# Graph attention with a dense mask: an ordering wait of GpSimd dropped, and shared semaphores split in two

## The diff under test

GpSimd's subtraction no longer waits until the two last heads of the tile before have been masked: it follows the making of `off` at once. The one counter `leaky_done` becomes two, one for each buffer `fo[:, s]`; `mask` waits for the count of each of the three chunks in place of the last one. Before a unit's first chunk is written, VectorE waits for the last use of all three transpose banks in place of one, and `reciprocals` waits for the exponentials of both heads in place of the second.

```diff
--- before.py
+++ after.py
@@ -471,13 +471,13 @@
         tp = ph.ps("tp", [P, TB, 512])
         po = ph.ps("po", [P, 512])
 
-        rows_done, off_done, adj_done, fo_done, spread, f1s_done = (
-            ph.sems(f"{n}0 {n}1") for n in "rows_done off_done adj_done fo_done spread f1s_done".split())
+        rows_done, off_done, adj_done, fo_done, leaky_done, spread, f1s_done = (
+            ph.sems(f"{n}0 {n}1") for n in "rows_done off_done adj_done fo_done leaky_done spread f1s_done".split())
         masked, neg_max, exp_done = (
             ph.sems(" ".join(f"{n}{h}" for h in range(H))) for n in "masked neg_max exp_done".split())
         turned, copied = (ph.sems(" ".join(f"{n}{k}" for k in range(TB))) for n in ("turned", "copied"))
-        leaky_done, heads_in, ot_done, back, den_ok, rec_done, heads_out = ph.sems(
-            "leaky_done heads_in ot_done back den_ok rec_done heads_out")
+        heads_in, ot_done, back, den_ok, rec_done, heads_out = ph.sems(
+            "heads_in ot_done back den_ok rec_done heads_out")
         block = ph.block()
         parts = 4
 
@@ -494,11 +494,6 @@
             i, b, h = unit
             k = (b * H + h) * NC + c
             return k % 2, i * (H * NC) + (k // 2 + 1)
-
-        def leaky_count(unit, c):
-
-            i, b, h = unit
-            return i * (2 * H * NC) + ((b * H + h) * NC + c + 1)
 
         def uses(unit, g):
 
@@ -551,8 +546,6 @@
                 for k in range(parts):
                     cols = slice(k * N // parts, (k + 1) * N // parts)
                     pool.wait_ge(off_done[b], i * parts + (k + 1))
-                    if k % (parts // 2) == 0:
-                        pool.wait_ge(masked[H - 2 + k // (parts // 2)], i * 2 + b)
                     pool.nop(nofuse=True)
                     pool.tensor_tensor(adj[:, b, cols], adj[:, b, cols], off[:, b, cols],
                                        ALU.subtract).then_inc(adj_done[b], 1)
@@ -620,17 +613,21 @@
                 c0, cn = CHUNKS[c]
                 s, number = chunk(unit, c)
                 if c == 0 and unit.later(-LB):
-                    dve.wait_ge(turned[BANKS[NG - 1]], uses(unit.later(-LB), NG - 1))
+                    for g in range(NG - TB, NG):
+                        dve.wait_ge(turned[BANKS[g]], uses(unit.later(-LB), g))
+
                 dve.wait_ge(fo_done[s], number)
                 dve.nop(nofuse=True)
                 dve.scalar_tensor_tensor(lg[:, unit.turn, c0:c0 + cn], f1s[:, h, c0:c0 + cn], F2S[:, bass.ds(i * 2 + b, 1), h],
-                                         fo[:, s, 0:cn], ALU.add, ALU.max).then_inc(leaky_done, 1)
+                                         fo[:, s, 0:cn], ALU.add, ALU.max).then_inc(leaky_done[s], 1)
 
             def mask(unit):
                 i, b, h = unit
                 if h == 0:
                     dve.wait_ge(adj_done[b], i * parts + parts)
-                dve.wait_ge(leaky_done, leaky_count(unit, NC - 1))
+                for c in range(NC):
+                    s, number = chunk(unit, c)
+                    dve.wait_ge(leaky_done[s], number)
                 dve.nop(nofuse=True)
                 dve.tensor_tensor_reduce(lg[:, unit.turn, :], lg[:, unit.turn, :], adj[:, b, :], 1.0, FLOOR, ALU.mult, ALU.max,
                                          mx[:, h, 0:1]).then_inc(masked[h], 1)
@@ -640,7 +637,8 @@
             def reciprocals(unit):
 
                 two = slice(unit[2], unit[2] + 2)
-                dve.wait_ge(exp_done[unit[2] + 1], tiles(unit))
+                for h in (unit[2], unit[2] + 1):
+                    dve.wait_ge(exp_done[h], tiles(unit))
                 dve.tensor_scalar(rec[:, 0, two], den[:, two], 1e-30, None, ALU.max).then_inc(den_ok, 1)
                 dve.wait_ge(den_ok, pairs(unit))
                 if unit.later(-H):
@@ -710,8 +708,8 @@
                 if h == 0 and c == 0:
                     pe.wait_ge(off_done[b], i * parts + parts)
                     pe.wait_ge(rows_done[b], i * H + H)
-                if some(leaky_count(unit, c) - 2):
-                    pe.wait_ge(leaky_done, leaky_count(unit, c) - 2)
+                if some(number - 1):
+                    pe.wait_ge(leaky_done[s], number - 1)
                 spans = [(n0, min(512, cn - n0)) for n0 in range(0, cn, 512)]
                 for n0, nn in spans:
                     pe.matmul(fo[:, s, n0:n0 + nn], IDB[:, :], off[:, b, c0 + n0:c0 + n0 + nn], start=True, stop=False)
@@ -773,7 +771,7 @@
                     if n >= first + 2:
                         pe.wait_ge(f1s_done[n % 2], n // 2)
                     elif first:
-                        pe.wait_ge(leaky_done, NC + n % 2 + 2)
+                        pe.wait_ge(leaky_done[n % 2], NC)
                     c0, cn = CHUNKS[n % NC]
                     for n0 in range(0, cn, 512):
                         nn = min(512, cn - n0)
```

## What the kernel has to compute

```python
logits = f1[:, None, :] + f2[:, :, None]          # per head: 2708 x 2708
w = jax.nn.leaky_relu(logits, 0.2)
masked = w * adj_mat
mask = adj_mat != 0.0
neg = jnp.where(mask, masked, -jnp.inf)
m = jnp.max(neg, axis=2, keepdims=True)
e = jnp.where(mask, jnp.exp(neg - m), 0.0)
attn = e / jnp.sum(e, axis=2, keepdims=True)
out = jnp.einsum('hnm,hmo->hno', attn, support)
```

## The kernel as it stood

| | us |
|---|---|
| median of 3 runs | 2718.63 |
| lowest and highest | 2717.6, 2719.07 |
| the profiled execution, its time | 2717.6 |
| its span | 2715.9 |

### Its profile

The page is one execution under the profiler, slowest core; times in us unless marked ns, Lnnn a source line. Parts: engine busy times, 40 slices in busy tenths (PEclk is TensorE's granted clock), DMA queues, the critical chain, the costliest instruction groups (busy, mean ns, idle before and its releaser), DMA issues. The chain is left out here.

```text
span 2715.9 us, 59651 instructions
## 1 busy us (share of the span) xinstructions
PE 2481.9 (91%) x20186; PEld 2029.7 (75%) x20187; DVE 2011.5 (74%) x4258; ACT 1614.1 (59%) x3050; POOL 1426.9 (53%) x1747
## 2 busy tenths in 40 slices
PE   6799999999975999097999999999689999999999
PEld 5377777777764998075777777777578888888888
DVE  5899989899945443787777777777667777777776
ACT  1577777777730332244666666666467777777775
POOL 6366666666451554432111122111388888888886
PEclk9799999999976999598999999999899999999999
DMA  2011111111054222301111111110000000000001
GB/s 99 21 43 49 56 43 43 43 63 43 22 197 148 70 72 62 126 16 35 55 41 41 41 41 41 45 58 21 7 1 0 0 0 0 0 0 0 0 0 41
DMA packets 43885, 114.26 MB, mean 42 GB/s; under 512 B 5621, under 2 KB 29918, under 8 KB 37982
## 3 DMA queue, kind: packets, MB, share of 16 engines
q1 hardware_dynamic: 38174, 97.16, 10.2%
q0 software_dynamic: 5568, 15.21, 1.8%
HBM read 99.21 MB, written 13.15 MB: 41 GB/s over the span
## 5 line engine op out<-in xcount | busy, mean ns | idle before, releaser
L2145 PE MATMUL f_pm<-f_wl,f_yt 128*128 128x256 f32 x2640 | 625.6, 380 | 0.0
L2145 PEld LDWEIGHTS f_pm<-f_wl,f_yt 128*128 128x128 f32 x2640 | 477.2, 191 | 51.6
L1089 POOL TENSOR_TENSOR ADJ<-ADJ,a_off 128x2708 f32<-128x2708 f32 x22 | 131.2, 5962 | 543.1 <-DVE ADJ L1168 543.1
L118 POOL TENSOR_SCALAR f_yy<-f_th,f_rs 128x255 f32<-128x255 f32 x660 | 367.5, 573 | 21.8 <-POOL f_rs L113 21.8
L526 ACT COPY a_wt<-a_tp 128x512 f32<-128x512 f32 x528 | 256.9, 566 | 155.3 <-PE a_tp L732 155.3
L1995 DVE SCALAR_TENSOR_TENSOR f_gg<-f_th,f_pm 128x512 f32<-128x512 f32 x319 | 219.0, 687 | 171.4 <-ACT f_th L2089 170.3
L549 POOL TENSOR_SCALAR a_off<-ADJ 128x677 bf16<-128x677 f32 x84 | 278.3, 3334 | 78.3 <-DMA ADJ<-in_adj 63.7
L626 DVE SCALAR_TENSOR_TENSOR a_lg<-a_f1s,F2S,a_fo 128x1024 f32<-128x1024 f32 (+1 forms) x264 | 294.5, 1152 | 30.8 <-issue 17.1
L1148 DVE CUSTOM_DVE_ANT_0 a_sc<-a_qk,ADJ 128x1024 f32<-128x1024 f32 (+1 forms) x264 | 288.3, 1093 | 30.4 <-PE a_qk L1246 30.4
L2089 ACT ACTIVATE f_th<-f_pm 128x512 f32<-128x512 f32 x319 | 190.5, 597 | 199.7 <-PE f_pm L2145 199.7
L1112 ACT ACTIVATE a_sc<-a_sc,a_mx 128x1024 f32<-128x1024 f32 (+1 forms) x264 | 277.7, 1052 | 45.3 <-DVE a_mx L1153 45.3
(11 more groups left out here) (295 smaller groups left out, 4572.0 us busy)
## 6 DMA issues: line engine op xcount, KB each, us to landing
ADJ<-in_adj SPq DMA_DIRECT2D x44, 1354.0 KB, 5.8
W<-in_L_ffn_w SPq DMA_DIRECT2D x32, 512.0 KB, 9.8
m_got<-YD SPq DMA_DIRECT2D x6, 768.0 KB, 10.4
out<-X SPq DMA_DIRECT2D x21, 128.0 KB
X<-in_x SPq DMA_DIRECT2D x3, 768.0 KB, 9.9
XD<-XF SPq DMA_DIRECT2D x3, 768.0 KB
m_b<-in_L_ffn_b SPq DMA_DIRECT2D x1, 2048.0 KB, 8.4
m_rows<-XD,SLOT POOLq DMA_INDIRECT x58, 2.8
```

The costliest lines, as they stand in the source:

```text
L118: return eng.tensor_scalar(out, x, rs[:, 0, bass.ds(t, 1)], rs[:, 1, bass.ds(t, 1)], ALU.mult, ALU.add)
L2145: mm = pe.matmul(out, yt[:, g, r, k, :], wl[:, k, :], start=(k == 0), stop=(k == KD - 1))
```

## Timing with the edit

Change in run time: +0.69%.

The changed kernel took 2739.38 us (2734.53 to 2740.8, 4 runs) beside 2718.3 us of the kernel before (2717.6 to 2719.07, 4 runs). The ratio is 1.0069, with a 95% interval from 1.0056 to 1.0084: slower by 0.6 to 0.8%, about 19 us by the ratio and 21 us by the medians. Nine executions of it are on record, and they fall into two groups: five took 2733.8 to 2735.5 us and four 2739.1 to 2740.8 us. The profiled one took 2733.8 us, with a span of 2732.0 us, 16.1 us over the span before.

The account below looks back on a forecast made before the run. The prediction took TensorE to bound the stage, busy 197.2 of 200 us. With no gain from earlier subtractions and added waits inside VectorE's slack, the sum was 0, giving 2719 us, range 2713 to 2732.

Parts of the forecast that it names:

- the sum on the critical path: Over the whole change: no busy work added or removed, so 0 on the path, give or take a few us.
- Four were to take 5.8 us: GpSimd's four subtractions, 1.46 us each, would end near 537.3 us instead of some 12 us later.
- The evidence offered: Three leaky chunks on VectorE took 3.46 us beside a subtraction and 3.35 us beside the making of `off`.
- The slack: VectorE, busy 181.3 of 200 us from 400 to 600 us, has about 0.7 us free per 7.4 us unit.
- The way to be slower: Masks stretch by the whole 3 us overlap per tile; 21 tiles cost 1 to 2 us each; slower by over 0.2%: 0.26.
- An earlier end of the subtractions: Gains nothing: the last two end at 514.85 us, and the first mask needing them starts at 516.87 us.
- The next `off`: Its start on GpSimd doesn't move: it waits for the tile's load, which the last mask releases as before.
- VectorE's added waits: About five more per unit, nearly all on things long done; up to 0.2 us, inside the 0.7 us slack.

## Looking back

### Why the prediction was wrong

The forecast was 2719 us, within 2713 to 2732, with no difference as the likeliest; the kernel took 2739.4 us.

**The main cause.** GpSimd's subtraction, no longer held back until the last masks of the tile before, runs while VectorE masks. Both read operands from SBUF, and they exclude each other: a mask that starts inside a subtraction waits until that instruction is nearly over, and a subtraction that is issued inside a mask waits for the mask. The masks went from 262.0 to 284.8 us in all, 22.8 us, in bursts of up to 1.28 us. While GpSimd subtracts for one tile, VectorE masks the third and fourth heads of the tile before; 20.2 us of the stretch fell on the third head and 1.9 us on the fourth. TensorE, which bounds this stage, waited 22.0 instead of 6.8 us for the leaky chunks that VectorE makes behind the masks. With only GpSimd's wait removed the kernel took 2733.2 us beside 2719.1 us; with only that wait put back into the changed kernel it took 2719.7 us, and the masks were back at 262.0 us.

**The step that failed: the sum on the critical path was put at 0.** It moved the subtractions under the masks at the price that they have beside leaky chunks. Four were to take 5.8 us; they took 8.53 us, and a mask 3.75 instead of 2.98 us. The evidence offered was three leaky chunks beside a subtraction, 3.46 us, against 3.35 us beside the making of `off`. The difference lies in a gap between the chunks: singly they took 1.28, 1.27 and 0.90 us in both places. And it says nothing on the masks: a leaky chunk takes one large tensor from SBUF and one from PSUM, a mask both from SBUF. The trace of before had no mask beside a subtraction, as the wait kept them apart. It did have a row that warned. The instructions that make `off` all have one shape, and they took these times (shortest, median, longest in ns):

```profile
L549 POOL TENSOR_SCALAR a_off<-ADJ x84: 2476/2671/4763, 76.7 to 712.3; 128x677 bf16<-128x677 f32 x84
```

while the subtractions, kept clear of the masks, took

```profile
L557 POOL TENSOR_TENSOR ADJ<-ADJ,a_off x84: 1473/1484/1496, 114.4 to 726.5; 128x677 f32<-128x677 f32 x84
```

and in the changed kernel

```profile
L550 POOL TENSOR_TENSOR ADJ<-ADJ,a_off x84: 1466/1482/4314, 87.2 to 738.6; 128x677 f32<-128x677 f32 x84
```

So in the kernel before GpSimd was already held up by as much as 2.3 us, and the records say by what: of the 42 instructions that took over 2.5 us to make their part of `off`, 40 were issued inside a mask, and each ended 2.34 to 2.36 us after that mask did, nearly the 2.48 us that such an instruction takes alone.

The Trainium skill, page "SBUF — State Buffer", section "SBUF: two separate sides", describes the shared port pair of VectorE and GpSimd as an exclusive lock: a VectorE instruction with two SBUF inputs and a GpSimd instruction that reads SBUF exclude each other, and whichever starts first has the pair for the whole instruction. For the subtraction the traces agree in both directions: 3.75 us for the mask that came second, 4.22 us for the subtraction that came second. For the making of `off` they differ from "the whole instruction", as told below. That the operands in SBUF are what the two contend for was not tested by moving one; what the runs add is that the leaky chunks, with one large tensor in SBUF, took at most 1283 ns in the changed kernel and 1282 ns before.

**The slack was read from an average.** VectorE was busy 181.3 of 200 us, 0.7 us free in a unit of 7.4 us and so 2.8 us in a tile, and the masks lost only 22.8 / 21 = 1.1 us per tile. The slack that counts is the one ahead of the next thing that TensorE needs, the first leaky chunk of the next unit, and it is used once. In one tile of the changed kernel a stretch of 0.77 us left TensorE waiting 0.40 us. In the kernel before, with GpSimd's wait in place, idle products were added to VectorE. In one lump per tile, at the first head, they took it 26.5 us, and 3.8 us more as seven masks met the making of `off`; the kernel lost 18.1 us. With 32.0 us of them spread over the four heads it lost 7.3 us. So time taken from VectorE in bursts can cause a loss of the size seen. The lumps stood at another head than the stretched masks, so this shows the size and not that nothing else took part.

**The way to be slower was named, and its mechanism was right; its price was not.** The prediction's strongest rival was that subtractions stretch the masks by their whole overlap of about 3 us per tile, with 1 to 2 us of it beyond the slack and a time of about 2750 us. The masks stretched by 1.1 us a tile, as a mask loses only the rest of the one subtraction that it meets and the next subtraction then waits for it; the kernel lost 0.9 us a tile, and the median was 2739 us. Being slower was given a chance of 0.26.

**What held.** An earlier end of the subtractions brought nothing. The next `off` didn't start earlier: GpSimd's time from the end of one tile's work to the load of the next is now idle (9.25 us in one tile, 209.6 us in all, against 63.7 before). VectorE's added waits stayed inside the slack when they came alone: the changed kernel with only GpSimd's wait put back had a ratio of 1.0002 (0.9993 to 1.0012), though they lengthen the gap ahead of a mask by 0.1 us and that ahead of a unit's first leaky chunk by as much.

**What stays open.** The removed wait alone lost 14.1 us and the whole change 19 to 21 us, though the masks lost less in the whole change (22.8 against 26.9 us). Whether the added waits bring the rest, once the masks have used the slack, is not separated by the intervals. The changed kernel's times lie in two groups, near 2735 and near 2740 us, and those with the wait alone removed from 2731.4 to 2733.9 us; both traces of the changed kernel are from the lower group, so what makes the upper one is not known.

### What to carry to other kernels

A wait that guards no data may hold two engines apart. Before it is dropped, list which instructions will run side by side that never did, and look for a row in which the same kinds met: a group of one shape whose longest time is far above its shortest is such a sign. Compare a delay with the slack ahead of the next hand-over, not with the idle share over a stage: some 30 us of VectorE's time cost 18.1 us in one lump per tile and 7.3 us spread over the heads.

### What the runs showed of the hardware

The exclusion is sharp. In the trace of the changed kernel 37 masks start inside a subtraction and are stretched. For each, the stretch over 2978 ns was worked out from the records, and the rest of the subtraction at the mask's start. They agree within a constant of 0.14 to 0.15 us. The first six (ns):

```
rest of the subtraction   716  1429   446  1074   229  1298
stretch of the mask       571  1284   305   929    84  1151
```

Two more start inside a subtraction and are not stretched. One started 76 ns before its end, less than the constant. The other started 3 ns after a subtraction's start, and there it was the subtraction that waited, 4.31 us in all. A subtraction takes 1.47 us alone, and the 21 that were issued inside a mask ended 1.34 to 1.35 us after it.

A further kernel had each subtraction replaced by a pass that only reads `adj` and writes it back times 1, 0.75 us alone. It took 2724.0 us beside 2719.1 us, and its masks lost 6.1 us. The same holds in it with a constant of about 0.155 us (714 and 558, 351 and 195, 571 and 416). So shorter instructions of GpSimd cost VectorE less, each time that they are met.

The making of `off` doesn't hold the mask up for its whole length. In the kernel before 20 masks start 1.5 us or more into one of its instructions of 2.48 us, and none takes over 2.982 us, though up to 0.97 us of the instruction is still to run. In the kernel with the lump of idle products seven masks start 0.11 to 0.21 us into such an instruction, and each takes 0.54 us longer, as here (GpSimd, then VectorE):

```profile
408.87 2.62 POOL L550 TENSOR_SCALAR a_off<-ADJ 128x677 bf16<-128x677 f32 x1 [2.92 <-DMA ADJ<-in_adj]
```

```profile
409.05 3.52 DVE L638 CUSTOM_DVE_ANT_0 a_lg<-a_lg,ADJ 128x2708 f32<-128x2708 f32 x1
```

In all seven the GpSimd instruction was itself issued inside an idle product, took 2.55 to 2.65 instead of 2.48 us, and ended 2.44 us after the mask's start, so it got going about 0.04 us ahead of the mask. In the same kernel a mask that started 1.24 us into such an instruction lost nothing, with 1.24 us of it still to run. That fits an instruction that reads in its first part only, some 0.7 us by an estimate from these numbers (0.04 + 0.54 us and the constant of about 0.15 us); the one-operand pass over as many columns takes 0.75 us in all. What fills the rest of the 2.48 us wasn't tried.
